# Attention of a fused block by pairs of heads, a scatter in pieces, and gathers one batch ahead

**Profiler page.** One profiled execution on the slowest core, in us unless ns is written; L12 is line 12 of the kernel. 1 busy time (PEld: TensorE's weight loads), 2 busy tenths in 40 slices (PEclk: granted clock), 3 DMA queues, 4 the chain that ended last, 5 costly groups with the idle time before them and its releaser, 6 DMA issues.

```text
span 1007.8 us, 13701 instructions
## 1 busy us (share of the span) xinstructions
PE 778.2 (77%) x3924; PEld 435.9 (43%) x3924; DVE 663.6 (66%) x1674; ACT 446.4 (44%) x966; POOL 310.1 (31%) x293
## 2 busy tenths in 40 slices
PE   5266649999999999999999994049579999979300
PEld 3123424455454454544545442024257777756200
DVE  5848658878888878788788883045166554467534
ACT  4143005666666666666666662026234444533100
POOL 5657212121231211221212107750105000156563
PEclk9678759999999999999999997569889999989755
DMA  9100213013030030310202125100013222223121
GB/s 312 62 1 1 41 23 56 11 27 39 2 57 10 19 48 1 51 16 12 55 1 44 23 59 181 52 24 1 21 29 94 59 59 59 65 77 92 50 61 44
DMA packets 51483, 48.85 MB, mean 48 GB/s; under 512 B 7890, under 2 KB 41298, under 8 KB 51154
## 3 DMA queue, kind: packets, MB, share of 16 engines
q1 hardware_dynamic: 47170, 39.51, 17.1%
q0 software_dynamic: 4096, 8.40, 2.8%
q10 hardware_dynamic: 144, 0.07, 0.0%
HBM read 18.32 MB, written 16.52 MB: 35 GB/s over the span
## 4 chain that ended last, share of the span: by engine, by line
PE 54%; DVE 17%; POOL 16%; issue 8%; DMA 2%; ACT 1%; SPq 1%; ACTq 0%; POOLq 0%; DVEq 0%
PE psum L600 11%; PE psum L586 11%; PE psum L610 11%; POOL back L1278 6%; PE psum L495 5%; DVE negmax L944 5%; PE psum L675 5%; PE psum L662 5%; POOL sorted_x L1266 5%; PE psum L571 3%; PE psum L500 2%; DMA back<-sorted_y,slot_of 2%; DVE X L821 1%; DVE stats_b L812 1%; POOL rstd_b L1173 1%
## 5 line engine op out<-in xcount | busy, mean ns | idle before, releaser
L754 ACT ACTIVATE PT<-psum 128x512 f32<-128x512 f32 x512 | 287.7, 596 | 223.6 <-PE psum L600 212.1
L944 DVE TENSOR_REDUCE negmax<-psum 128x1 f32<-128x512 f32 x512 | 332.6, 681 | 60.8 <-PE psum L586 60.4
L586 PE MATMUL psum<-KS,QS 128*128 128x512 f32 x512 | 236.9, 468 | 79.2 <-DVE negmax L944 66.7
L600 PE MATMUL psum<-QS,KS 128*128 128x512 f32 x512 | 214.8, 422 | 5.0 <-ACT PT L754 2.8
L586 PEld LDWEIGHTS psum<-KS,QS 128*128 128x128 f32 x512 | 98.6, 193 | 180.6 <-DVE negmax L944 93.0
L788 ACT ACTIVATE act_h<-psum,consts_sb 128x128 f32<-128x128 f32 x312 | 88.8, 368 | 115.7 <-PE psum L495 107.9
L610 PE MATMUL psum<-PT,vaug 128*32 128x512 f32 x1024 | 138.0, 608 | 0.0
L600 PEld LDWEIGHTS psum<-QS,KS 128*128 128x128 f32 x512 | 96.7, 190 | 71.6 <-ACT PT L754 54.3
L1278 POOL DMA_INDIRECT back<-sorted_y,slot_of x64 | 63.6, 994 | 119.9 <-DMA sorted_y<-ys 101.3
L1266 POOL DMA_INDIRECT sorted_x<-X,slot_of x64 | 62.2, 971 | 92.1 <-DVE slot_of L1086 73.2
L662 PE MATMUL psum<-W_sb,xsT 128*128 x156 | 85.3, 630 | 6.3 <-DVE xsT L1106 4.5
(11 more groups left out here) (169 smaller groups left out, 844.9 us busy)
## 6 DMA issues: line engine op xcount, KB each, us to landing
xs<-sorted_x SPq DMA_DIRECT2D x78, 64.0 KB, 1.9
sorted_y<-ys SPq DMA_DIRECT2D x78, 64.0 KB
QS<-hi SPq DMA_DIRECT2D x64, 64.0 KB
KS<-hi SPq DMA_DIRECT2D x64, 64.0 KB
W_sb<-in_W SPq DMA_DIRECT2D x16, 256.0 KB
sorted_x<-QS SPq DMA_DIRECT2D x1, 3520.0 KB, 15.1
X<-in_x SPq DMA_DIRECT2D x8, 256.0 KB, 7.4
QS<-lo SPq DMA_DIRECT2D x32, 64.0 KB
```

The costliest lines, as they stand in the source:

```text
L586: pe.matmul(bank("max", t), QS[s][:, h, q * P:(q + 1) * P], KS[s][:, G, :], start=True, stop=True).then_inc(bank_full("max", t)[0], 1)
L600: pe.matmul(bank("score", t), KS[s][:, G, kt * P:(kt + 1) * P], QS[s][:, h, :], start=True, stop=True).then_inc(bank_full("score", t)[0], 1)
L754: act.activation(PT[t % PTS][:, :], bank("score", t), ACT.Exp, scale=SCORE_SCALE).then_inc(bank_read("score", t)[0], 1)
L944: dve.tensor_reduce(negmax[:, n % 2, i:i + 1], bank("max", t), AX.X, ALU.max, negate=True).then_inc(bank_read("max", t)[0], 1)
```

**Timings so far.**

| What | us |
|---|---|
| Time, median of 3 | 1005.72 |
| Time of the profiled execution | 1009.62 |
| Its span | 1007.8 |
| DVE reduction L944, 512 of them | 332.6 busy |
| ACT exponential L754, 512 of them | 287.7 busy |
| POOL scatters L1266, 64 of them | 62.2 busy |
| POOL gathers L1278, 64 of them | 63.6 busy |
| One clearing of KS at L1179 in the chain | 1.80 |

**Reference program.**

```python
q = q * cos + _rotate_half(q) * sin
k = k * cos + _rotate_half(k) * sin
scores = jnp.einsum('bhqd,bhkd->bhqk', q, k) / sqrt(HD)
attn = jax.nn.softmax(scores, axis=-1)
ao = jnp.einsum('bhqk,bhkd->bhqd', attn, v)
attn_out = ao @ Wo + bo
x1 = _layernorm(x + attn_out, g1, be1)
gate_probs = jax.nn.softmax(x1 @ Wg + bg, axis=-1)
topk_p, topk_i = jax.lax.top_k(gate_probs, K)
...
h = gelu(jnp.einsum('bsd,edf->bsef', x1, W1) + b1)
y = jnp.einsum('bsef,efd->bsed', h, W2) + b2
moe_out = jnp.einsum('bse,bsed->bsd', comb, y)
return _layernorm(x1 + moe_out, g2, be2)
```

**Modification.**

- A tick is now two heads of one unit: two matmuls of 24 (max) or 25 (score) contraction rows at two 32-row groups into two adjacent banks, one reduction and one exponential over both banks (2 x 512). There are 32 ticks a batch, and LEAD, PTS and the positions of all stages are halved.
- QS has no zero rows: 4 x 512 columns a partition in place of 16 x 512. A unit's four heads now lie in the four row groups at one G, so the maxima are sent by four transfers, and the columns of ao are placed accordingly.
- Banks: max two pairs (0-1, 2-3), score one pair (4-5), pv bank 6, all side work bank 7; before, max 0 to 2, score 3 and 4, pv 5, side 6 and 7.
- Experts' weights have memory of their own and are loaded in batch 1; sorted_x is zeroed from it beforehand; the clearing of KS and QS is gone.
- The first group's scatter is one token tile (2 transfers) a tick; the second's is spread over the expert loop.
- gather(b + 1) stands ahead of combine(b).

```diff
 BANK = 512
 K = 2
 G4 = 4
-LEAD = 24
+LEAD = 12
 AHEAD = 8
 BACKS = 4
 NUMBERS = 8
 DEEP = 4
-PTS = 8
+PTS = 4
 
 
...
     units = B * G4
     for n in range(units):
-        at(16 * n + 18 - LEAD, "turn_max", n)
-        at(16 * n + 18 - LEAD, "send_max", n)
+        at(8 * n + 9 - LEAD, "turn_max", n)
+        at(8 * n + 9 - LEAD, "send_max", n)
         for kt in range(TB):
-            at(16 * n + 4 * kt + 6, "pv", n, kt)
-        at(16 * n + 21, "collect", n)
+            at(8 * n + 2 * kt + 3, "pv", n, kt)
+        at(8 * n + 11, "collect", n)
     for b in range(1, B):
-        r = 64 * (b - 1)
-        at(r - 28, "h2_stats", b)
-        at(r - 24, "h2_norm", b)
-        at(r - 14, "h2_turn", b)
+        r = 32 * (b - 1)
+        at(r - 14, "h2_stats", b)
+        at(r - 12, "h2_norm", b)
+        at(r - 7, "h2_turn", b)
         for n in range(2):
             for j in range(2):
-                at(r - 10 + 8 * n + 3 * j, "rope", b, n, j)
-            at(r - 4 + 8 * n, "hi", b, n)
-            at(r + 2 + 8 * n, "stack", b, n)
-        at(r + 8, "v_mm", b)
+                at(r - 5 + 4 * n + j, "rope", b, n, j)
+            at(r - 2 + 4 * n, "hi", b, n)
+            at(r + 1 + 4 * n, "stack", b, n)
+        at(r + 4, "v_mm", b)
     for b in range(B):
-        r = 64 * b + 64
-        at(r + 9, "ao_turn", b)
-        at(r + 12, "ao_mm", b)
-        at(r + 15, "x1_stats", b)
-        at(r + 17, "x1_norm", b)
-        at(r + 26, "x1_turn", b)
-        at(r + 29, "g_mm", b)
+        r = 32 * b + 32
+        at(r + 5, "ao_turn", b)
+        at(r + 6, "ao_mm", b)
+        at(r + 8, "x1_stats", b)
+        at(r + 9, "x1_norm", b)
+        at(r + 13, "x1_turn", b)
+        at(r + 15, "g_mm", b)
         for k in range(22):
-            at(r + 31 + k, "route", b, k)
+            at(r + 16 + k // 2, "route", b, k)
     for k in range(8):
-        at(64 * groups[0][1] + 54 + 2 * k, "sort", 0, k)
-    at(64 * (B - 1) + 1, "moe_in", 0)
-    for tick in range(-LEAD, 64 * B + 16):
-        if tick + LEAD < 64 * B:
+        at(32 * groups[0][1] + 28 + k // 2, "sort", 0, k)
+    for t in range(groups[0][1] * TB):
+        at(32 * groups[0][1] + 32 + t, "scatter", 0, t)
+    at(32, "moe_in", 0)
+    for tick in range(-LEAD, 32 * B + 8):
+        if tick + LEAD < 32 * B:
             plan.append(("max", tick + LEAD))
-        if 0 <= tick < 64 * B:
+        if 0 <= tick < 32 * B:
             plan.append(("score", tick))
         plan += side.pop(tick, [])
     rest = [stage for tick in sorted(side) for stage in side[tick]]
@@ -124,10 +126,12 @@
 
     plan.append(("late", 0))
     nt = sum(tiles_of)
-    sides = rest + [("sort", 1, k) for k in range(8)] + [("shift", b) for b in range(B)]
-    back = []
+    sides = rest + [("sort", 1, k) for k in range(8)] + [("scatter", 1, t) for t in range(groups[1][0] * TB, groups[1][1] * TB)] + [("shift", b) for b in range(B)]
+    back = [("gather", groups[0][0])]
     for b in range(*groups[0]):
-        back += [("gather", b), ("combine", b, 0), ("combine", b, 1), ("combine", b, 2), ("combine", b, 3)]
+        if b + 1 < groups[0][1]:
+            back.append(("gather", b + 1))
+        back += [("combine", b, 0), ("combine", b, 1), ("combine", b, 2), ("combine", b, 3)]
     for j in range(nt + AHEAD + 2):
...
@@ -180,12 +184,12 @@
             rings = {"dt_mm": (0, 1), "decay": (2, 3), "y_mm": (4,), "o_mm": (5,)}
             rings.update({name: (6, 7) for name in ("h2_turn", "rope", "v_mm")})
         else:
-            rings = {"max": (0, 1, 2), "score": (3, 4), "turn": (0,), "up": (1, 2), "hidden": (3, 4), "down": (5,)}
-            rings.update({name: (6, 7) for name in ("h2_turn", "rope", "v_mm", "turn_max", "collect", "ao_turn", "ao_mm", "x1_turn", "g_mm")})
+            rings = {"max": (0, 2), "score": (4,), "turn": (0,), "up": (1, 2), "hidden": (3, 4), "down": (5,)}
+            rings.update({name: (7,) for name in ("h2_turn", "rope", "v_mm", "turn_max", "collect", "ao_turn", "ao_mm", "x1_turn", "g_mm")})
             if stage[0] == "pv":
-                rings["pv"] = (5,) if stage[2] == 0 else ()
+                rings["pv"] = (6,) if stage[2] == 0 else ()
             if stage[0] == "sort":
-                rings["sort"] = (6, 7) if stage[2] == 0 else ()
+                rings["sort"] = (7,) if stage[2] == 0 else ()
...
             bank_of[stage] = (k, uses[k])
 
+            covered = (k, k + 1) if name in ("max", "score") else (k,)
+            before_of[stage] = sorted({holder[i] for i in covered if i in holder})
+            holder.update({i: bank_of[stage] for i in covered})
...
+        zeros = Region(nc, keep.at - 4 * E * (2 * FF + D)).place("zeros", [P, E * FF * 2])
         late_at = keep.at
-        KS[1] = keep.place("KS1", [P, G4, L], F32R)
-        QS[1] = keep.place("QS1", [P, H, L], F32R)
+        KS = [keep.place(f"KS{i}", [P, G4, L], F32R) for i in range(2)]
+        QS = [keep.place(f"QS{i}", [P, G4, L], F32R) for i in range(2)]
         rest_at = keep.at
 
         ssm = Region(nc, rest_at)
@@ -302,7 +312,7 @@
         mid = Region(nc, rest_at)
...
             def send_max(n):
-                b, g = unit(n)
-                s, r = b % 2, 32 * g + MAXROW
+                b, G = unit(n)
                 sp.wait_ge(*bank_read("turn_max", n))
-                sp.dma_start(QS[s][r:r + 1, g * G4:(g + 1) * G4, :].bitcast(F32), maxT[:, n % 2, :].bitcast(F32)).then_inc(signal(f"max_in_{n % 4}"), 16)
+                for g in range(G4):
+                    r = 32 * g + MAXROW
+                    sp.dma_start(QS[b % 2][r:r + 1, G, :].bitcast(F32), maxT[g * TB:(g + 1) * TB, n % 2, :].bitcast(F32)).then_inc(signal(f"max_in_{n % 4}"), 16)
 
             def moe_in(_):
-                sp.wait_ge(*bank_full("score", 64 * (B - 1) - 1))
+                sp.wait_ge(signal("zeroed"), 32)
                 for e in range(E):
                     sp.dma_start(W1[:, e, :], a["W1"][e]).then_inc(signal("moe_weights_in"), 16)
                     sp.dma_start(W2[:, e, :, :], a["W2"][e].rearrange("(f p) d -> p f d", p=P)).then_inc(signal("moe_weights_in"), 16)
@@ -456,8 +458,6 @@
...
             def maxima(t):
-                n, i = t // 16, t % 16
-                (b, g), G, q = unit(n), i // TB, i % TB
-                s, h = b % 2, g * G4 + G
+                n, q, h = t // 8, t % 8 // 2, t % 2
+                b, G = unit(n)
                 free("max", t)
-                if t % 64 == 0:
-                    pe.wait_ge(signal(f"q_stack_in_{s}"), stacked(b, 0))
-                    pe.wait_ge(signal(f"k_stack_in_{s}"), stacked(b, 1))
-                    pe.wait_ge(signal(f"ones_row_in_{s}"), 16 * G4)
-                pe.matmul(bank("max", t), QS[s][:, h, q * P:(q + 1) * P], KS[s][:, G, :], start=True, stop=True).then_inc(bank_full("max", t)[0], 1)
+                if t % 32 == 0:
+                    pe.wait_ge(signal(f"q_stack_in_{b % 2}"), stacked(b, 0))
+                    pe.wait_ge(signal(f"k_stack_in_{b % 2}"), stacked(b, 1))
+                for j in range(2):
+                    r = 32 * (2 * h + j)
+                    last = pe.matmul(pair("max", t)[:, j, :], QS[b % 2][r:r + MAXROW, G, q * P:(q + 1) * P], KS[b % 2][r:r + MAXROW, G, :], start=True, stop=True)
+                last.then_inc(bank_full("max", t)[0], 1)
 
             def turn_max(n):
                 free("turn_max", n)
-                pe.wait_ge(*bank_read("max", 16 * n + 15))
+                pe.wait_ge(*bank_read("max", 8 * n + 7))
                 pe.transpose(bank("turn_max", n)[0:G4 * TB, 0:P], negmax[:, n % 2, :], ident[:, :]).then_inc(bank_full("turn_max", n)[0], 1)
 
             def score(t):
-                n, i = t // 16, t % 16
-                (b, g), kt, G = unit(n), i // G4, i % G4
-                s, h = b % 2, g * G4 + G
+                n, kt, h = t // 8, t % 8 // 2, t % 2
+                b, G = unit(n)
                 free("score", t)
-                if i == 0:
-                    pe.wait_ge(signal(f"max_in_{n % 4}"), 16 * (n // 4 + 1))
-                pe.matmul(bank("score", t), KS[s][:, G, kt * P:(kt + 1) * P], QS[s][:, h, :], start=True, stop=True).then_inc(bank_full("score", t)[0], 1)
+                if t % 8 == 0:
+                    pe.wait_ge(signal(f"max_in_{n % 4}"), 16 * G4 * (n // 4 + 1))
+                if t % 32 == 0:
+                    pe.wait_ge(signal(f"ones_row_in_{b % 2}"), 16 * G4)
+                for j in range(2):
+                    r = 32 * (2 * h + j)
+                    last = pe.matmul(pair("score", t)[:, j, :], KS[b % 2][r:r + MAXROW + 1, G, kt * P:(kt + 1) * P], QS[b % 2][r:r + MAXROW + 1, G, :], start=True, stop=True)
+                last.then_inc(bank_full("score", t)[0], 1)
 
             def pv(n, kt):
-                b, g = unit(n)
+                b, G = unit(n)
                 if kt == 0:
                     free("pv", n, 0)
                     pe.wait_ge(*bank_read("v_mm", b))
-                for G in range(G4):
```

(99 more changed lines are left out.)

**Effect.** Slower: a run takes 7.7% more time than it did.

The changed kernel took 1122.82 us (median of 12 runs, 1077.82 to 1168.2) against 1007.83 us for the kernel before (1004.71 to 1010.14): slower, by 115 us on the medians. The ratio is 1.0767, with a 95% interval of 1.0723 to 1.0811; it compares the three fastest runs of the changed kernel, 1077.82 to 1089.14 us, with the kernel before, since its runs spread by 8% and the slower ones had the lower granted clock (0.734 over the fastest run, 0.657 over the slowest). The profiled run took 1147.89 us, with a span of 1146.1 us and a mean clock of 0.669 (before: 0.894).

A forecast was written before the change was run, and what follows sets the result against it. It took attention to be bound by PE, DVE and ACT waiting for each other in order, and the scatter by POOL. 1006 - 35 (attention) - 39 (scatter) - 22 (tail) - 5 (clearing) = 905 us, range 868 to 958.

The forecast's parts named there:

- The rival: Attention: small row groups and waits drop the clock to 1.2 GHz; 74 us a batch, end at 1017 us; slower 0.07.
- Overlap of row groups, wide tiles: Attention: two row groups overlap; double-width reduction about 1.2 us, exponential about 1.0 us; 1.85 us a pair.
- near 65 us: Attention: if row groups merely don't overlap, a batch stays near 65 us and the end near 945 us.
- Scatter in pieces: Scatter: DVE's 53.1 us wait for POOL shrinks to 14 us when the 48 scatters are split; 39 us less.
- Gathers a batch ahead: Tail: with gathers ahead of combines, eight gathers and the root pace about 11.5 us; 5 intervals x 4.5 = 22 us less.
- Clearing: Between the dt steps: clearing of KS1 and QS1, 1.8 us a piece, goes; 5 us less.
- 35 us less: Attention: 32 pairs at 1.85 us make 60 us a batch against 64.4 us, 8 x 4.5 in all.

**Why the prediction was wrong.**

- **The main cause is TensorE's clock.** The forecast was 905 us, with attention at 2.4 GHz and 60 us a batch; the kernel took 1122.82 us. With matmuls of 24 and 25 contraction rows in place of 128 the granted clock stood at 0.50 (1.2 GHz) over whole batches, and a batch took 99.1 us. With only the number of rows edited in the kernel before (same matmuls in the same order, same rings and timetable) the clock in 250 to 350 us fell from 1.00 to 0.66 and the time rose from 1007.88 to 1134.99 us. With only the 128 rows put back in the changed kernel (and the memory layout, the clearing and the late weight load that they need) the clock was 1.00 in attention and the time 1007.31 us. That is 115 us less than the changed kernel on the medians, and 76 us less on the fastest run of each, so the few rows, with the overlap that comes with them, account for the whole loss.
- **It is not how long PE is busy.** With 24 and 25 rows in the kernel before PE was busy for 35.42 of 36 us at a clock of 0.50; with 128 rows and the new rings it was busy for 87% at a clock of 1.00. In the changed kernel itself PE was busy for 84% over five batches at a clock of 0.58, and with extra 128-row matmuls ahead of every second pair of heads it was again busy for 84%, at 0.88. The Trainium skill ("TensorE: Matmul & The Clock Gate", Part 1) says that the gate is set by how busy PE has been recently. Here busy time as the profile counts it does not decide it; whether the matmuls have 128 rows or few does. One fall did come within a wait of PE of 5.91 us, so a pause may add to it; that wasn't tested.
- **What stays open is rows against overlap.** Wherever matmuls had 24 rows, some of them also ran at the same time in different row groups. That concurrent small matmuls put less work into the array in all is nearly the same statement, and no run with few rows and no overlap, or with four row groups at once, was made.
- **The rival was named, with too low a chance and too low a price.** The forecast had the fall of the clock, by small row groups and waits, as its strongest way to the other side, at 74 us a batch and 1017 us, within a chance of 0.07 for slower. As to the rows its mechanism was right; waits by themselves, with 128 rows, left the clock at 1.00. The price was off: a batch cost 99.1 us. PE was busy for 84.9 us of it, 2.65 us a pair of heads where the forecast had 2.3, since at the low clock the value matmuls (1.94 us in place of 1.07 us for eight) and the side matmuls grow too; and for 0.44 us a pair it stood still, by up to 1.12 us at a time for the exponential on the single score pair.
- **Overlap of row groups, wide tiles: right.** Two maximum matmuls took 0.50 us together, the wide reduction 1.22 us (forecast 1.2), the wide exponential 1.02 us (forecast 1.0). In two stretches of 24 us at full clock a pair took about 1.9 us (forecast 1.85). That a whole batch would take 60 us at full clock isn't shown: with extra 128-row matmuls, at a clock of 0.98 to 1.00, it took 73.3 to 74.9 us, the extra work included.
- **Attention in pairs was no gain without the overlap.** With 128 rows, at full clock, a batch took 71.6 us, against 64.4 us before and the "near 65 us" that the forecast gave for row groups that don't overlap. In the rows read, exponentials followed each other at up to 2.56 us, though each takes 1.03 us, because matmul and exponential alternate on a single pair of banks with the value matmuls between. How much of the 7.2 us each ring has wasn't measured.
- **Scatter in pieces: right.** Forecast 39 us less; alone in the kernel before, that stretch shrank by 44.6 us.
- **Gathers a batch ahead: right, too large.** Forecast 22 us, measured 13.4 us alone and 12.9 us with 128 rows in the changed kernel. The forecast counted five intervals of 11.5 us between combines (the steps that scale and norm one batch's expert results). In the kernel before with only the pieces and the gathers ahead, the seven intervals ran from 8.2 to 19.9 us, 13.7 us on the mean, against 15.7 us in the kernel before. Why the pace wasn't met wasn't tested.
- **Clearing: small, as forecast.** The root of the norm ahead of attention came 3.6 us earlier for batch 1 (138.28 to 134.68 us), forecast 5 us. But the loads of the experts' weights, early now that they have memory of their own, held up the maxima once, for the wait of 5.91 us, where the longest such wait with a late load was 1.9 us; the forecast had nothing for it, and over the whole run it made less than 1 us of difference (6.3 us of such waits against 5.9 us).
- **The failed step** is the term "35 us less" for attention: 60 us a batch, which takes for the new small matmuls the 2.4 GHz of the old ones. The sum had no term for the clock and left its fall to the chance of 0.07. The runs showed 1.2 GHz over whole batches and 99.1 us a batch: the five batches that the sum had some 22 us shorter came out 135.6 us longer.

**What to carry to other kernels.**

Before a full-height, zero-padded matmul is cut to a row group, ask what its rows did for the clock: here padding that looked like waste (the other rows of one operand were zeros, which add nothing to a product) held TensorE at 2.4 GHz, and dropping it cost more than all overlap and the rest of the change brought. When a change packs matmuls, keep its other parts separate: the pieces of the scatter and the gathers ahead, alone, gave 948.44 us, the best time of this study. And when two evictions are joined into a wide one, count how many tiles remain in the ring: the wide exponential saved 0.17 us a pair (two of 0.596 us against one of 1.024 us), and with a score ring down to one pair and one bank for all side work a batch of 32 pairs took 7.2 us longer at full clock.

**What was unexpected about the hardware.**

- Adding work made a kernel faster: 256 more matmuls of 128 rows took the changed kernel from 1122.82 to 1054.01 us, as the clock over the run rose from at most 0.734 to at least 0.874; nearly the same with 24 rows took it to 1193.45 us.
- The low clock held for long with PE at work: 0.50 throughout 434 to 632 us of the changed kernel with PE busy for 86%, and 0.50 over 36 us of the kernel before with 24 rows, with PE busy for 35.42 us. It rose for some tens of us around stretches with the projections over 128 rows (228 to 252 us and 316 to 356 us), in a few batches and not in others, which goes with the spread of 8% between runs of one kernel on one core.
